# Attention prologue of a macaron layer: stacks ahead of three loads, splits between two engines exchanged, seven groups of maxima ahead of the loop

### Which function is being tuned?

```
x = x + 0.5 * ffn(layernorm(x))        # 8 experts, each token goes to one
x = x + attention(layernorm(x))        # 16 heads of 16, 4 key/value groups, causal
x = x + 0.5 * ffn(layernorm(x))        # the same weights again
```

### Which lines change?

It touches only the prologue and the first three iterations of the loop. Five things change.

1. SP issues loads 1 to 4, then the first batch's stack parts, then loads 5 to 7 and the two loads of constant rows. Before, all seven loads and the constant rows stood ahead of the stack parts.
2. `WARM_MID` goes from 12 to 5, one warm matmul is added behind the first transposes, and `WARM_NEXT` goes from 20 to 26.
3. The second batch's splits (`a_split_dve2(1)`, `a_split_dve3(1)`) go from POOL to DVE. The Newton steps of batches 2 to 4 and `ln_apply(2)` go from DVE to POOL.
4. Seven groups of maxima are done ahead of the loop instead of four, and each iteration then does one, group n + 7. The first scores stand ahead of the seventh group. The second batch's projections, done before the first maximum until now, stand behind the second and third maximum; the third batch's projections, the third and fourth batch's transposes and the row transposes move to later maxima.
5. On DVE the sums of batches 2 to 4 stand ahead of `ln_apply(1)`, and `ln_stats(1, 1)` between the two subtractions of the first batch. On ACT the third batch's evacuation and the fourth's move behind neighbouring steps.

```diff
@@ constants
-WARM_MID = 12
-WARM_NEXT = 20
+WARM_MID = 5
+WARM_NEXT = 26
@@ SP
-            for b in range(B):
-                if b == 1:
-                    sp.wait_ge(s_fin[0], 1)
-                sp.dma_start(xt[...], x2d[...]).then_inc(s_x[b], 16)
-            sp.dma_start(Ks[KROWS:MROWS + 1]..., krows).then_inc(s_one, 16)
-            sp.dma_start(Qs[KROWS:MROWS]..., qrows).then_inc(s_one, 16)
+            load_middle(0)
+            sp.wait_ge(s_fin[0], 1)
+            for b in range(1, BA):
+                load_middle(b)
             a_stack_q(sp, 0, 0)
             a_stack_k(sp, 0, 0, slice(1, 3))
             a_stack_q(sp, 0, 1)
             a_stack_q(sp, 0, 2)
+            for b in range(BA, B):
+                load_middle(b)
+            sp.dma_start(Ks[KROWS:MROWS + 1]..., krows).then_inc(s_one, 16)
+            sp.dma_start(Qs[KROWS:MROWS]..., qrows).then_inc(s_one, 16)
@@ POOL
             ln_newton(1, 1, seen)
-            a_split_dve2(1, p)
-            a_split_dve3(1, p)
+            ln_newton(1, 2, seen)
+            ln_apply(2, p)
             ln_apply(3, p)
             a_split_dve2(2, p)
+            a_split_dve3(2, p)
             a_mask(0)
-            a_split_dve3(2, p)
@@ ACT
             a_vt_act(1, PRO_KV[1])
-            ln_evacuate(1, 2, PRO_T[2])
             a_split_act3(1)
             a_stack_k(a, 1, 1)
+            ln_evacuate(1, 2, PRO_T[2])
...
             a_split_act2(2)
+            a_split_act3(2)
+            ln_evacuate(1, 3, PRO_T[3])
             for u in range(3):
                 a_exp(0, u)
-            a_split_act3(2)
@@ DVE
-            ln_stats(1, 1, seen)
             a_split_k(0, PRO_KV[0])
             a_split_dve2(0)
+            ln_stats(1, 1, seen)
             a_split_dve3(0)
-            ln_apply(1)
             for t in range(*tiles(1, 2)):
                 ln_sums(1, t, seen)
+            ln_apply(1)
             v.wait_ge(s_const, 2)
             a_split_v(0, PRO_KV[0])
-            ln_stats(1, 2, seen)
-            ln_newton(1, 2, seen, v)
-            a_split_k(1, PRO_KV[1])
-            ln_apply(2)
             for m in range(NG):
                 for k in range(3):
                     a_max_dve(m, k)
+                    if (m, k) == (0, 0):
+                        ln_stats(1, 2, seen)
                     if (m, k) == (0, 2):
-                        a_split_v(1, PRO_KV[1])
+                        a_split_k(1, PRO_KV[1])
+                    if (m, k) == (1, 0):
+                        a_split_dve2(1)
                     if (m, k) == (1, 2):
                         a_neg_dve(0)
                     if (m, k) == (2, 0):
                         a_neg_copy(0)
-                        a_split_k(2, PRO_KV[2])
-                    if (m, k) == (3, 0):
-                        a_split_v(2, PRO_KV[2])
+                        a_split_v(1, PRO_KV[1])
+                        a_split_dve3(1)
             a_neg_dve(1)
-            a_neg_copy(1)
+            a_split_k(2, PRO_KV[2])
+            for m in range(NG, NG + 3):
+                for k in range(3):
+                    a_max_dve(m, k)
+                    if (m, k) == (NG, 0):
+                        a_neg_copy(1)
+                    if (m, k) == (NG, 2):
+                        a_split_v(2, PRO_KV[2])
@@ PE
             warm(WARM_MID)
             ln_transpose(1, 0, PRO_T[0])
+            warm(1)
             a_proj_q(0, PRO_Q[0])
             a_proj_kv(0, PRO_KV[0])
             warm(WARM_NEXT)
             ln_transpose(1, 1, PRO_T[1])
             a_vt_pe(0, PRO_KV[0])
-            a_proj_q(1, PRO_Q[1])
-            a_proj_kv(1, PRO_KV[1])
             for m in range(NG):
                 for k in range(3):
                     a_max_pe(m, k)
...
+            for m in range(NG, NG + 3):
+                for k in range(3):
+                    a_max_pe(m, k)
...
@@ loop, DVE and PE
-                own = maxima(n)
-                m, more = own[0], m_left(n)
+                m, more = n + NG + 3, n + NG + 3 < NG * B
```

More of the change, by code:

```diff
@@ L1629, in _ @@
             a_stack_q(sp, 0, 2)
+            for b in range(BA, B):
+                load_middle(b)
+            sp.dma_start(Ks[KROWS:MROWS + 1].rearrange("o r g s -> o (r g s)"), krows).then_inc(s_one, 16)
+            sp.dma_start(Qs[KROWS:MROWS].rearrange("o r h s -> o (r h s)"), qrows).then_inc(s_one, 16)
             a_stack_q(sp, 1, 0)
@@ L1829, in _ @@
                     a_split_dve2(b + 3)
-                if (g == 1 and 1 <= b < B - 1) or n == 2:
+                if g == 1 and b < B - 1:
                     a_neg_copy(b + 2)
@@ L1835, in _ @@
                     a_max_dve(m, 2)
-                if g == 0 and 1 <= b < B - 1:
+                if g == 0 and b < B - 1:
                     a_neg_dve(b + 2)
-                for x in own[1:]:
-                    for k in range(3):
-                        a_max_dve(x, k)
-                if n == 1:
-                    a_neg_dve(2)
                 if g == 0 and b + 5 < B:
@@ L1903, in _ @@
                     if (m, k) == (0, 1):
+                        a_proj_q(1, PRO_Q[1])
+                    if (m, k) == (0, 2):
+                        a_proj_kv(1, PRO_KV[1])
+                    if (m, k) == (1, 1):
+                        a_vt_pe(1, PRO_KV[1])
+                    if (m, k) == (2, 0):
+                        a_neg_pe(0)
+                    if (m, k) == (2, 1):
+                        pe.wait_ge(a_ms, 1)
                         ln_transpose(1, 2, PRO_T[2])
-                        a_vt_pe(1, PRO_KV[1])
-                    if (m, k) == (0, 2):
+                    if (m, k) == (2, 2):
                         pe.wait_ge(a_q32, 1)
                         a_proj_q(2, PRO_Q[2], (0,))
-                    if (m, k) == (1, 0):
+                    if (m, k) == (3, 0):
                         a_proj_q(2, PRO_Q[2], (1,))
-                    if (m, k) == (1, 1):
+                    if (m, k) == (3, 1):
                         pe.wait_ge(a_v, 1)
@@ L1914, in _ @@
                         a_proj_kv(2, PRO_KV[2])
-                    if (m, k) == (2, 0):
-                        a_neg_pe(0)
-                    if (m, k) == (2, 2):
-                        a_vt_pe(2, PRO_KV[2])
-            pe.wait_ge(s_one, 32)
-            pe.wait_ge(a_v, 2)
-            for u in range(3):
-                a_scores(0, u)
-            a_neg_pe(1)
+            for m in range(NG, NG + 3):
+                for k in range(3):
+                    a_max_pe(m, k)
+                    if (m, k) == (NG, 0):
+                        a_neg_pe(1)
+                    if (m, k) == (NG, 1):
+                        a_vt_pe(2, PRO_KV[2])
+                    if (m, k) == (NG + 1, 0):
+                        pe.wait_ge(a_ms, 2)
+                        ln_transpose(1, 3, PRO_T[3])
+                    if (m, k) == (NG + 1, 2):
+                        pe.wait_ge(s_one, 32)
+                        pe.wait_ge(a_v, 2)
+                        for u in range(3):
+                            a_scores(0, u)
             for n in range(NG * B):
                 b, g = divmod(n, NG)
-                own = maxima(n)
-                m, more = own[0], m_left(n)
+                m, more = n + NG + 3, n + NG + 3 < NG * B
                 if n + 1 < NG * B:
@@ L1964, in _ @@
                     a_max_pe(m, 2)
-                for x in own[1:]:
-                    a_max_pe(x, 0)
                 if g == 0 and b + 3 < B:
@@ L1982, in _ @@
                     a_heads_pe(n - 1)
-                for x in own[1:]:
-                    a_max_pe(x, 1)
-                    a_max_pe(x, 2)
                 if g == 3 and b + 4 < B:
```

20 lines of the change are left out of this document (3 added, 17 removed).

### Where does the old version spend its time?

The page is one execution under the profiler, slowest core; times in us unless marked ns, Lnnn a source line. Parts: engine busy times, 40 slices in busy tenths (PEclk is TensorE's granted clock), DMA queues, the critical chain, the costliest instruction groups (busy, mean ns, idle before and its releaser), DMA issues.

```text
span 412.1 us, 8366 instructions
## 1 busy us (share of the span) xinstructions
PE 369.6 (90%) x3126; PEld 292.6 (71%) x3134; DVE 243.7 (59%) x732; ACT 142.8 (35%) x296; POOL 170.4 (41%) x274
## 2 busy tenths in 40 slices
PE   8999999999996858869999999998699999989980
PEld 6769999999953545536566665655399999989670
DVE  4889943222223656588878778889757875222220
ACT  3221111111110434635767657677334111111110
POOL 1040425454121325555667664565812214643111
PEclk9999999999998979999999999999989999999996
DMA  8959941289211943203223042200210101389100
GB/s 263 409 171 373 309 158 62 67 287 336 91 35 42 244 93 91 56 8 91 70 57 111 13 123 69 59 28 28 58 58 31 47 25 56 95 337 314 55 17 21
DMA packets 27055, 50.04 MB, mean 121 GB/s; under 512 B 4458, under 2 KB 20590, under 8 KB 25975
## 3 DMA queue, kind: packets, MB, share of 16 engines
q1 hardware_dynamic: 19118, 25.10, 19.4%
q0 software_dynamic: 4512, 21.50, 15.4%
q10 hardware_dynamic: 3376, 2.80, 2.4%
HBM read 35.16 MB, written 6.55 MB: 101 GB/s over the span
## 4 chain that ended last, share of the span: by engine, by line
PE 69%; DVE 17%; issue 4%; DMA 4%; ACT 2%; another core or an unknown queue 1%; SPq 1%; POOLq 0%; DVEq 0%; ACTq 0%
PE bank L990 26%; PE bank L1035 13%; DVE mxa L1451 3%; PE bank L1508 3%; PE bank L1536 3%; PE bank L1261 3%; PE bank L1421 3%; PE bank L534 2%; PE bank L1007 2%; PE bank L1565 2%; PE bank L957 2%; DMA area<-area 2%; PE bank L1414 2%; PE bank L584 1%
## 5 line engine op out<-in xcount | busy, mean ns | idle before, releaser
L990 PEld LDWEIGHTS bank<-area,W 128*128 128x128 f32 x1024 | 120.4, 194 | 3.9 <-ACT area L1111 2.0
L990 PE MATMUL bank<-area,W 128*128 128x128 f32 x1024 | 121.5, 277 | 1.3 <-ACT area L1111 1.2
L1201 DVE TENSOR_TENSOR area<-area,bank 128x512 f32<-128x512 f32 x34 | 23.4, 688 | 71.1 <-issue 55.3
L1515 ACT ACTIVATE area<-bank 128x512 f32<-128x512 f32 x96 | 53.8, 597 | 29.7 <-PE bank L1508 29.3
L1035 PE MATMUL bank<-W,area 128*128 128x256 f32 x256 | 61.0, 381 | 0.4 <-DVE area L1186 0.4
L1524 POOL TENSOR_SCALAR_AFFINE_SELECT area<-area 128x512 f32<-128x512 f32 x64 | 40.8, 651 | 45.6 <-ACT area L1515 45.2
L1122 ACT ACTIVATE area<-bank 128x512 f32<-128x512 f32 x34 | 20.3, 597 | 101.9 <-PE bank L990 87.1
L1035 PEld LDWEIGHTS bank<-W,area 128*128 128x128 f32 x256 | 46.1, 190 | 6.8 <-issue 1.8
L1451 DVE TENSOR_REDUCE mxa<-bank 128x2 f32<-128x512 f32 x64 | 42.9, 672 | 8.6 <-PE bank L1423 8.6
L884 POOL DMA_INDIRECT x2d<-area,sidx x17 | 17.1, 1006 | 55.7 <-DVE area L1186 54.5
L884 POOL DMA_INDIRECT out<-area,sidx x17 | 17.1, 1005 | 54.2 <-DVE area L1186 53.5
(11 more groups left out here) (198 smaller groups left out, 569.2 us busy)
## 6 DMA issues: line engine op xcount, KB each, us to landing
W<-wall SPq DMA_DIRECT2D x24, 512.0 KB, 8.8
area<-area SPq DMA_DIRECT2D x48, 128.0 KB, 2.4
area<-x SPq DMA_DIRECT2D x8, 256.0 KB, 5.3
area<-x2d SPq DMA_DIRECT2D x8, 256.0 KB, 5.0
rows<-area ACTq DMA_DIRECT2D x8, 256.0 KB, 2.4
area<-JV SPq DMA_DIRECT2D x40, 32.0 KB, 1.9
cb<-constb ACTq DMA_DIRECT2D x1, 296.0 KB, 4.5
area<-x,gidx POOLq DMA_INDIRECT x18, 3.6
```

What stands on the lines that cost most here:

```text
L990: last = pe.matmul(ps[:, i * P:(i + 1) * P], W[:, w:w + P], xT[:, j % 2, c, :], start=(c == 0), stop=(c == C - 1))
L1201: v.tensor_tensor(out, sil[:, n % 2, :], bank[2 + n % 2][:], ALU.mult).then_inc(f_h[l], 1)
L1515: a.activation(PT[:, n % 2, u * 512:(u + 1) * 512], bank[u][:], ACT.Exp, scale=D ** -0.5).then_inc(a_e, 1)
```

### What were the times without the change?

| | |
|---|---|
| median of three runs | 410.45 us |
| profiled execution: its time | 413.94 us |
| profiled execution: span | 412.1 us |
| mean granted clock of PE | 0.976 |
| PE busy | 369.6 us (90%) |
| PE weight loads | 292.6 us (71%) |
| DVE busy | 243.7 us (59%) |
| ACT busy | 142.8 us (35%) |
| POOL busy | 170.4 us (41%) |
| chain that ended last | PE 69%, DVE 17%, issue 4%, DMA 4%, ACT 2% |
| bytes moved by DMA | 50.04 MB, mean 121 GB/s |

### What was expected?

PE carries the loop; ahead of it a DMA wait, then DVE-paced maxima. 144.8 + 0.35 + 19.9 + 0.5 + 0.4 = 165.95; fourth values at 181.2 instead of 187.42, so 410.45 - 6.2 = 404.2 us, range 402.0 to 408.8.

### Faster or slower?

Change in run time: -1.0%.

The changed kernel takes 405.31 us in the median of six runs (404.85 to 408.31), the kernel before 410.12 on the same chip; the ratio is 0.9897, 95% interval 0.9865 to 0.9929. It is faster by 1.0%. The forecast was 404.2, with 402.0 to 408.8 as its range. By the ratio the gain is 4.2 us and by the medians 4.8, where 6.2 had been forecast: the sign was right and the size near, the path to them only in part. Medians and ranges here count every execution, while the ratios leave out those that took over 1.5% more than the quickest of their kernel (one with the loads later, two with the warm counts of before and the fillings, one in the second run of V's copy first with the fillings).

What follows compares the result with a forecast made beforehand.

Steps and rivals of the forecast that it cites:

- The transfers: SP's queue before the first maximum: 984 KB moved behind the stacks, 4.1 us of transfer; last part lands at 144.8.
- The front: Before the first projections: seven warm matmuls fewer save 1.45 us; first stack issue at 136.7 instead of 138.11.
- The price of the second warm count: Ahead of the second transposes: the 26 warm matmuls, 0.224 us each, end at 141.8; no gain counted.
- The second transposes: Before the first maximum: start at 143.3 instead of 141.6, end at 144.2, under the stacks' landing at 144.8.
- Ahead of the loop: Seven groups of maxima: DVE paces with 19.9 us, PE's 15.3 stays below; 0.5 of projection waits; seventh group done at 165.95.
- the first of the signs: Ahead of the loop: the prediction is wrong if PEclk shows 0.50 after 142.
- The half-clock rival: PE breaks at 141.8 to 143.3 and 144.2 to 144.8 bring 6.8 us of half clock; 3.0 us late, 407.2; chance 0.19.
- The port: Ahead of the loop: DVE's last two subtractions meet POOL's normalisations and lose 0.2 us each, 0.4 in all.
- the rival of 2.4: Ahead of the loop: both DVE subtractions wait for a whole POOL normalisation, 2.4 us instead of 0.4; 406.2; chance 0.08.
- PE as the bound: PE at half clock through all seven groups, 15.3 us become 30.6; 9.6 late, 413.8, slower by 0.8%; chance 0.08.
- hidden anyway: Stack parts themselves fill the queues, last lands after 7.0 us at 148.6; 7.2 us late, 411.4, no difference; chance 0.08.
- The loop's first three groups: Fourth values 14.4 us after the first, at 181.2; up to 1.3 us the first batch lacks left in.

Runs made afterwards that it cites:

- the loads later: Changed kernel with loads 5 to 7 and the constant rows issued behind the second batch's first stack parts; 409.19 us, ratio 0.9961 to the kernel before.
- the warm counts of before and the fillings: Changed kernel with ScalarE's V copy ahead of its two stack issues, nine warm matmuls between maxima, WARM_MID 12, WARM_NEXT 20, no added single one; 404.95 us, 0.9839.
- V's copy first with the fillings: Changed kernel with ScalarE's second-batch V copy ahead of its two stack issues and nine warm matmuls between maxima; 404.05 us (0.9863), again 402.22 us (0.9827).
- SP's order alone: Kernel before with only the first batch's stack parts moved ahead of loads 5 to 7 and the constant rows on SP; 406.59 us, ratio 0.9918.
- V's copy first: Changed kernel with ScalarE's copy of V for the second batch ahead of its two stack issues; 404.93 us, ratio 0.9892 to the kernel before.
- the fillings: Nine more warm matmuls between the maxima of the second and third group; alone on the changed kernel 406.14 us, ratio 0.9906 to the kernel before.
- SP's list undone: Changed kernel with all seven loads and the constant rows put back ahead of the stacks on SP; 412.98 us, ratio 1.0067 to the kernel before.

### Why was the prediction right or wrong?

*The transfers: right, and the gain there was a little larger than forecast.* SP's eight stack issues stand back to back from 135.2 (136.1 on the time of before; forecast 136.7). With the loads out of their way the stacks of q land 2.4 to 3.2 us after issue, the last of them at 143.4 on the time of before, where my bounds were 143.9 and 145.9 and I had taken the middle. The first maximum starts 6.6 us earlier; 5.2 had been forecast. That this one step carries the change is shown by SP's order alone, at 0.9918.

*The front: right in the profile of the changed kernel, wrong in others.* Five warm matmuls end in time, and PE had 1.00 in the first projections in that profile. In those of V's copy first and of the loads later it had 0.50 there until 136.7 and 136.9, at 1.8 us. I had given this case no chance of its own.

*The price of the second warm count: perhaps missed.* I gave the 26 no value but that they end at 141.8. With 20, PE entered the moved projections at half clock in one profile and at full clock in another, so what the six are worth stays open.

*The second transposes: right, 0.7 us early.* They start at 141.74 (142.6 on the time of before; forecast 143.3), with DVE's list and POOL's Newton as written.

*Ahead of the loop: this is the step that failed.* "DVE paces" gave 22.0 us from the first maximum to the first values. It took 26.5. The rows, on which the sum rested, come from a stretch with no DMA issue in ScalarE's way and PE at full clock. PE's clock was 0.50 from 151.2 to 158.0, which is the first of the signs by which the prediction said that it would be wrong, and DVE's seventh group was done at 169.05, not 166. Two terms were left out. First, ScalarE's own issues into the second batch's stack, counted at nothing, with the copy of V queued behind them: 2.82 us, and PE waited 3.55. The question to ask, what is queued behind an issue on its engine, I had asked of SP and not of ScalarE. Second, PE's half clock there, which the sum put at nothing. In the profile of V's copy first it came without that break, behind a stretch in which splits and reductions filled DVE and PE was busy 59%. With V's copy first and the fillings the first values follow the first maximum by 22.6 us in both profiles, and the stretch is 54.8 and 55.3 us where I had 56.4. So the sum comes out near, in part by luck: DVE is busy 18.7 of those 22.6 us, as neighbouring instructions overlap, where I had added up 19.9, and waits for PE longer than the 0.5 us that I had allowed.

*The half-clock rival: right in mechanism and price, wrong in place and chance.* I gave it 0.19 and looked for it in the breaks before 144. Those did nothing in these profiles. It came at 151.2 and 151.6 in the two profiles of the changed kernel, for 6.8 us in both, as I had taken from the earlier trace rows. With what led to it, it cost 3.5 us (a stretch of 58.8 against 55.3 with the fillings); 3.0 had been forecast. That the two agree is partly chance, since the 3.5 include what PE's wait cost.

*The port: no loss on DVE.* DVE's four subtractions took 0.67, 0.41, 0.67 and 0.41 us, so the 0.4 us for contention were too many and the rival of 2.4 is out. In the changed kernel they hardly met POOL's normalisations (0.2 us of overlap, at 153.64). With V's copy first they did: a subtraction of 0.67 us started at 153.93, in the middle of two POOL normalisations (151.85 for 2.46 us), and was not held up; the next pair on POOL, beside the last subtraction, took 2.73 instead of 2.46. By the rule of the Trainium skill (SBUF — State Buffer, Who interferes with whom) the one that comes second is blocked to the end of the other. The 0.67 does not bear that out. POOL's side does, in the changed kernel's own profile, where a Newton step of POOL that began 0.06 us behind DVE's first subtraction took 0.68 us instead of 0.20 and ended 0.07 behind it:

```profile
147.50 0.67 DVE L1342 TENSOR_TENSOR area<-area 128x512 f32<-128x512 f32 x1
147.56 0.68 POOL L420 TENSOR_SCALAR nw<-nw 128x6 f32<-128x6 f32 x1
```

So where there was a loss, POOL had it, 0.3 to 0.5 us.

*PE as the bound, hidden anyway: both out.* PE was at half clock for 6.8 us and not for the whole phase, and the last stack part took 2.4 us and not 7.

*The loop's first three groups: 13.7 us instead of 14.4.* The lighter first batch is worth 0.7 us, half of the 1.3 that I had named and left in.

Why the forecast was still near: the maxima started 1.4 us earlier than forecast, the loop's first groups took 0.7 less, and the phase between took 4.5 more. The sum of these is 2.4 late; the stretch is 58.8 us where 181.2 - 124.78 = 56.4 had been forecast. The time of the profiled execution, 407.15 where 407.7 had been forecast, is luck: of the 6.7 us that its span is shorter, 3.8 are the stretch, 0.85 lie ahead of it and 2.0 behind, where nothing was changed.

### What carries over to other kernels?

Where a queue's order holds up the first consumer, one moved group of transfers can be worth the whole of a larger rewrite: try it alone first. A DMA issue on a compute engine is an instruction with a length, and that length can be four times the usual one, so nothing that PE waits for should stand behind it. And when work is moved between engines, read afterwards how busy PE is in the thin places, not only where it stands still: with V's copy first, nine useless matmuls took 4.1 to 4.6 us off the stretch in the profiles, and 1.2 to 2.7 us off the time by ratios of different sets. A profile of one execution is not the median, so count over several before a cause is called found.

### What did the runs show of the hardware?

A DMA issue on ScalarE or SP took 0.55 to 0.68 us as a rule. In the changed kernel's profile one on each of the two engines took 2.2 us at the same time, both ending at 150.26, with three loads of 256 KB and the constant rows issued 5 to 7 us before. Such pairs stand near 148 to 151 in four of the eleven profiles with this order of transfers. But the loads are not needed for a long issue: in the kernel before, with all its loads issued by 137, one on SP took 1.99 us at 155.63, and issues of 1.3 to 1.9 us stand on SP inside the loop of every kernel.

The traces have a rival that I had overlooked. Each records transfers of 16 KB on a queue that the profile calls q8, of kind "instruction". Between 130 and 215 us the fourteen traces have 38 issues of over 1.2 us on SP and ScalarE, and all 38 overlap such a transfer, though these are under way only 5 to 8% of that time. In the changed kernel one runs from 148.08 to 149.87. With V's copy first and the fillings it runs from 145.20 to 146.52 instead, while nothing is issued, and the issues near 148 take 0.86 us at most. The lines of that queue, for the changed kernel at 148.0 to 150.3 and the kernel before at 155.6 to 157.7:

```profile
q8 instruction: 1, 0.02, 4.8%
...
q8 instruction: 1, 0.02, 4.5%
```

SP's list undone and the loads later, the two runs without long issues there, had theirs at 156.38, beside the end of one issue, and at 148.11, beside none, so they do not tell the two causes apart. That the transfer holds the issues up is not shown: not every issue that overlaps one is long, and no run moved it alone. It would also mean that the fillings act in two ways, since the transfer comes earlier in all five of their profiles (144.7 to 147.2).

PE at 59% busy over 3.8 us, with no single break over 0.7 us, was followed by 6.8 us at 0.50; at 83 to 88% over 8 us with the fillings it kept 1.00. But at 43% over 3.8 us, with a break of 2.12 us, it kept 1.00 as well, and the same 1.43 of 4.20 us was followed by 0.50 in one profile and by 1.00 in another. What decides is open.

The same program's time spreads by 3.5 to 7 us from one execution to the next on one core (404.85 to 408.31 and 403.65 to 408.54 for the changed kernel, 406.59 to 412.51 and 407.21 to 412.83 for the one before), and clock stretches of this kind, present or absent in the profiles, are of that size. That they make the spread is likely and was not shown, since one execution of each kernel was traced, and two of the changed one.
